# Second experts: slots 32 to 59 join the loop of 512-row slots

**Profiler page.** The page is one execution under the profiler, slowest core; times in us unless marked ns, Lnnn a source line. Parts: engine busy times, 40 slices in busy tenths (PEclk is TensorE's granted clock), DMA queues, the critical chain, the costliest instruction groups (busy, mean ns, idle before and its releaser), DMA issues. The chain is left out here.

```text
span 2054.7 us, 37634 instructions
## 1 busy us (share of the span) xinstructions
PE 1876.6 (91%) x12098; PEld 1414.8 (69%) x12098; DVE 1483.0 (72%) x3283; ACT 1229.3 (60%) x1870; POOL 1046.4 (51%) x1229
## 2 busy tenths in 40 slices
PE   7999999992899999999789999998988699998895
PEld 6998889992788888888435445444443488887863
DVE  5777877863566666667489898898988466765659
ACT  4444444430566666666587887887777167776730
POOL 3356665553234333334465676676743457777730
PEclk9999999995899999999799999999999799999998
DMA  8455434313555554556324223222421076555669
GB/s 312 151 182 186 168 143 144 148 45 109 162 185 185 190 174 174 177 182 224 121 76 135 96 73 114 78 76 95 131 73 37 26 247 198 176 163 156 175 230 349
DMA packets 136792, 311.56 MB, mean 152 GB/s; under 512 B 36030, under 2 KB 66976, under 8 KB 132576
## 3 DMA queue, kind: packets, MB, share of 16 engines
q1 hardware_dynamic: 106144, 267.69, 38.5%
q0 software_dynamic: 30528, 42.37, 5.9%
HBM read 202.59 MB, written 147.56 MB: 170 GB/s over the span
## 5 line engine op out<-in xcount | busy, mean ns | idle before, releaser
L2066 DVE TENSOR_TENSOR c_att<-c_p_s,adj 128x1024 f32<-128x1024 f32 x256 | 300.4, 1215 | 60.2 <-PE c_p_s L1607 60.2
L1883 ACT ACTIVATE c_att<-c_att 128x1024 f32<-128x1024 f32 x256 | 268.8, 1056 | 119.4 <-DVE c_att L2066 112.3
L1183 POOL DMA_INDIRECT moe_y<-b_y,b_goal x144 | 165.2, 1147 | 317.4 <-DVE b_y L1242 282.4
L2428 POOL DMA_INDIRECT moe_y<-adj,d_goal x236 | 239.9, 1017 | 104.0 <-issue 61.4
L222 PE MATMUL b_p_y<-b_w2h,b_hh 128*128 128x256 f32 x576 | 169.0, 293 | 8.5 <-DVE b_hl L228 6.1
L659 POOL DMA_INDIRECT moe_in<-a_xn,a_rows x128 | 141.5, 1105 | 57.6 <-issue 28.6
L228 DVE TENSOR_TENSOR b_hl<-b_ht,b_hh 128x512 fp32r<-128x512 f32 (+1 forms) x160 | 101.6, 639 | 84.7 <-ACT b_ht L1397 84.6
L223 PE MATMUL b_p_y<-b_w2l,b_hh 128*128 128x256 f32 x576 | 160.8, 279 | 0.0
L224 PE MATMUL b_p_y<-b_w2h,b_hl 128*128 128x256 f32 x576 | 160.7, 279 | 0.0
L1566 POOL DMA_INDIRECT moe_in<-c_xn,c_rows x128 | 131.1, 1025 | 50.7 <-issue 36.9
L1620 PE MATMUL c_p_o<-c_att,c_xp 128*32 128x512 f32 x1024 | 140.3, 621 | 6.1 <-ACT c_att L1883 3.9
(11 more groups left out here) (290 smaller groups left out, 5632.7 us busy)
## 6 DMA issues: line engine op xcount, KB each, us to landing
b_w<-in_moe_w SPq DMA_DIRECT2D x80, 512.0 KB, 5.0
moe_in<-b_zeros SPq DMA_DIRECT2D x65, 520.0 KB, 10.9
adj<-in_adj SPq DMA_DIRECT2D x32, 1024.0 KB, 5.6
d_xin<-moe_in SPq DMA_DIRECT2D x38, 520.0 KB, 3.7
b_xin<-moe_in SPq DMA_DIRECT2D x32, 520.0 KB, 5.4
c_g<-moe_y SPq DMA_DIRECT2D x32, 512.0 KB, 6.1
moe_y<-c_zeros SPq DMA_DIRECT2D x32, 512.0 KB
d_w<-in_moe_w SPq DMA_DIRECT2D x64, 256.0 KB
```

The lines of the kernel that those rows point to most:

```text
L1183: pool.indirect_dma_start(out=m["moe0_y"], out_offset=bass.IndirectOffsetOnAxis(ap=goal[:, h, t:t + 1], axis=0), in_=y[:, h, t, :], in_off ...
L1883: act.activation(part, part, ACT.Tanh).then_inc(att_ready, 1)
L2066: dve.tensor_tensor(att[:, u % 2, 2 * c:2 * c + 2, :], p_s[:, 2 * c:2 * c + 2, :], adj[:, h, u % T, :].unsqueeze(1).broadcast_to([P, 2, N] ...
L2428: pool.indirect_dma_start(out=m["moe1_y"], out_offset=bass.IndirectOffsetOnAxis(ap=goal[0:n, j, t:t + 1], axis=0), in_=y[0:n, j, t, :], in ...
```

**Timings so far.**

| | before |
|---|---|
| time, median of 3 runs | 2055.59 us (2054.6 to 2056.4) |
| the profiled execution's own time | 2056.52 us |
| its span in the trace | 2054.7 us |
| TensorE matmul busy | 1876.6 us (91%) |
| VectorE busy | 1483.0 us (72%) |
| ScalarE busy | 1229.3 us (60%) |
| GpSimd busy | 1046.4 us (51%) |
| scatters of the second experts (L2428) | 236, 239.9 us busy |

**Reference program.**

```python
def _L1_ffn_ref(x, gate_w, w1, w3, w2, sw1, sw3, sw2):
    E, K, D, H, NSH, ROUTE_SCALE, CAP = 64, 2, 256, 128, 2, 2.5, 512
    ...
    top_scores, top_idx = jax.lax.top_k(scores, K)
    ...
    flat_e = top_idx.reshape(-1)
    x_pairs = jnp.repeat(xf, K, axis=0)
    ...
    buf = jnp.zeros((E, CAP, d), dtype=xf.dtype).at[flat_e, pos].set(x_pairs, mode='drop')
    h = jax.nn.silu(jnp.einsum('ecd,edh->ech', buf, w1)) * jnp.einsum('ecd,edh->ech', buf, w3)
    y = jnp.einsum('ech,ehd->ecd', h, w2)
    ...
    routed = (y_pairs.reshape(-1, K, d) * top_scores[..., None].astype(xf.dtype)).sum(axis=1)
    shared = jax.nn.silu(xf @ sw1) * (xf @ sw3) @ sw2
    return (shared + routed).reshape(bs, slen, d)
```

**Patch.** The loop over groups of four slots runs to group 15 instead of group 8, so it takes slots 4 to 59 instead of 4 to 31, and slots 2 to 59 all have 128 x 4 = 512 rows. Slots 60 to 63 stay straight code with shapes by rank.

```diff
-FULL_QUADS = 8
+FULL_QUADS = 15
...
 def slot_shape(s):
-    if not isinstance(s, int) or s < FIXED:
+    if not isinstance(s, int) or s < DEEP1 * FULL_QUADS:
         return P, T
     most = min(CAP, 2 * TOK // (s - FIXED + 1))
     tiles = T if most > (T - 1) * P else T - 1
     return 16 * -(-most // (16 * tiles)), tiles
```

**After the run.** The kernel now needs 1.5% more time.

The changed kernel takes 2084.79 us (median of 6 runs, 2079.74 to 2090.5) against 2055.09 us for the kernel before (6 runs, 2049.94 to 2056.58). The ratio is 1.0149, with a 95% interval of 1.0128 to 1.0169: slower, by more than was forecast.

What follows compares the result with a forecast made beforehand. TensorE was taken to bound 512-row slots: 28 slots at 5.34 us make 149.5 us instead of 130.0 us, 19.5 us more, passing whole to the end. Forecast 2075.5 us, slower by 0.97%, range 2069.5 to 2080.5.

Steps and rivals of the forecast that it cites:

- The pace of a 512-row slot, 5.34 us by TensorE: Second experts: TensorE bounds a 512-row slot at 5.34 us, so slots 32 to 59 take 149.5 us.
- The room before: Kernel before, result copy of slot 31 to that of slot 59: put at 130.0 us, so the change adds 19.5 us.
- Four scatters still just fit under 5.34 us: GpSimd in slots 32 to 59: four scatters a slot at 1.30 us each stay within TensorE's 5.34 us.
- The 153 us: Slots 32 to 59 if scatters take 1.37 us each, as in the loop's later part: 153 us, 23 us more.
- Slots 60 to 63 keep their shapes: Last four slots, straight code behind the loop: shapes unchanged, and no added time was forecast for them.
- The tail follows TensorE: Shared expert starts when the last slot is done; sums wait only 1.3 us for loads, so the shift comes through whole.

**Why the prediction of 2075.5 us was too low.**

The main cause of the measured 29.7 us has two halves. At TensorE's pace for 512 rows the 28 slots from 32 to 59 take 148.3 us, where they took 133.9 us before, which is 14.4 us. The fourth scatter, which every one of these slots now needs, makes GpSimd fall behind, and the wait for its scatters to land costs the rest: 7.5 us in slots 32 to 59, and 7.5 us from slot 59 to the shared expert, in the four short slots behind. With the fourth scatter of slots 44 to 59 left out and every column kept, the kernel took 2069.55 us with slots 32 to 59 in straight code, against 2078.4 us there with all scatters, and 2073.48 us with them in loops, against 2084.8 us for the change.

- **The pace of a 512-row slot, 5.34 us by TensorE: right.** Where scatters don't hold them up, slots run at 5.34 us, in the loop and outside it. Only the last of the 28 is shorter, 4.08 us where no scatter held it up, as TensorE does the narrower up projection of slot 60 in it. So the 28 slots at this pace are 148.3 us and not the forecast's 149.5 us.
- **The room before: read one slot off.** The forecast took the result copy at 1953.81 us for slot 59's, and so 130.0 us for the 28 slots. It is slot 58's; slot 59's begins at 1957.66 us, and the stretch was 133.9 us. (By the same slip slots 44 to 59 were put at 4.16 us each; they took 70.4 us, 4.4 us each.) TensorE's pace was thus worth 14.4 us and not 19.5 us. The run with full columns and three scatters from slot 44 on bears the size out: these 28 slots took 148.6 us. The slip hid 5.1 us of the errors below.
- **"Four scatters still just fit under 5.34 us": this step failed.** In slots 44 to 59 of the changed kernel GpSimd issued 64 in 89.93 us, 1.41 us each or 5.6 us a slot. At their shortest they do fit, but with only 0.2 us to spare a slot, and a lag is then hardly made good. Up to slot 28 they come in step, until GpSimd pauses once (timeline of GpSimd in the changed kernel: start us, us, instruction, idle time before it):

```profile
1808.09 0.98 POOL L2428 DMA_INDIRECT moe_y<-adj,d_goal  x1 [0.30 <-issue]
1809.47 0.98 POOL L2428 DMA_INDIRECT moe_y<-adj,d_goal  x1 [0.40 <-ACT adj L2390]
1812.46 0.98 POOL L2428 DMA_INDIRECT moe_y<-adj,d_goal  x1 [2.01 <-issue]
```

At their closest, scatters follow each other every 1.29 us, 5.15 us for four, so 0.2 us a slot could be won back. From the pause to slot 61 GpSimd runs without a break, and later in the loop it needs more than that (the same timeline, with VectorE beside it):

```profile
1880.37 0.17 DVE L2477 COPY d_goal<-d_xin 128x4 uint32<-128x4 uint32 x1 [2.50 <-DMA moe_y<-adj,d_goal]
1880.45 0.68 DVE L228 TENSOR_TENSOR d_hl<-d_ht,d_hh 128x512 fp32r<-128x512 f32 x1
1880.67 1.32 POOL L2428 DMA_INDIRECT moe_y<-adj,d_goal  x1 [0.30 <-issue]
...
1882.18 1.02 DVE L228 TENSOR_TENSOR d_wl<-d_w,d_wh 128x512 fp32r<-128x512 f32 x2
...
1882.29 1.43 POOL L2428 DMA_INDIRECT moe_y<-adj,d_goal  x1 [0.30 <-issue]
...
1884.03 0.98 POOL L2428 DMA_INDIRECT moe_y<-adj,d_goal  x1 [0.30 <-issue]
...
1885.31 0.98 POOL L2428 DMA_INDIRECT moe_y<-adj,d_goal  x1 [0.30 <-ACT adj L2390]
...
1886.60 1.14 POOL L2428 DMA_INDIRECT moe_y<-adj,d_goal  x1 [0.30 <-issue]
...
1887.93 1.02 DVE L228 TENSOR_TENSOR d_wl<-d_w,d_wh 128x512 fp32r<-128x512 f32 x2
...
1888.04 1.43 POOL L2428 DMA_INDIRECT moe_y<-adj,d_goal  x1 [0.30 <-issue]
```

Here four scatters take 1888.04 - 1882.29 = 5.75 us and set the slot's pace: VectorE's copy of targets waits 2.50 us for scatters to land, its subtractions follow at once, and each time a scatter issued beside them takes 1.43 or 1.32 us and not 0.98 us. That the two engines keep each other in that step is read from the timeline; no run moved them apart or took the pause away. So slots 32 to 59 took 155.8 us and not 148.3 us, 7.5 us of lag. The 153 us that the forecast named for a slower GpSimd came nearer, but by luck: its 1.37 us a scatter was read in a stretch where GpSimd waited for ScalarE's copy once a slot, and shows TensorE's pace and the pause.

The kernel before has the same pause and falls behind too: at slot 42 the first scatter starts 5.2 us behind the result copy. But its slots of three scatters make the lag good, and at slot 50 it is 1.40 us, as ahead of the pause (1.38 us; timelines of the kernel before):

```profile
1812.12 0.98 POOL L2428 DMA_INDIRECT moe_y<-adj,d_goal  x1 [2.01 <-issue]
...
1920.94 0.85 ACT L2390 ACTIVATE adj<-d_p_y 112x512 f32<-112x512 f32 x2
...
1922.34 0.95 POOL L2428 DMA_INDIRECT moe_y<-adj,d_goal  x1 [0.43 <-issue]
```

The change gives these slots a fourth scatter and so takes the relief away: at slot 59 the first scatter starts 5.5 us behind the copy (1985.32 and 1979.86 us).

- **"Slots 60 to 63 keep their shapes", so nothing was added for them: this step failed, by 7.5 us.** The short slots behind inherit the queue of the long ones. VectorE waits there for the scatters of slot 58, TensorE runs dry for 3.4 us, and then works at the lower of its two clock levels (timeline of VectorE, then windows with the columns of the page: 0.50 is half of full speed, 1.2 GHz):

```profile
1988.86 0.17 DVE L2477 COPY d_goal<-d_xin 96x3 uint32<-96x3 uint32 x1 [5.29 <-DMA moe_y<-adj,d_goal]
```

```profile
1986.00:1989.40 3.40, 0.06 (x1) 0.00 (x0) 0.54 (x3) 0.46 (x2) 2.48 (x4) 0.88 0.98 321
1989.40:1995.00 5.60, 5.09 (x21) 4.77 (x21) 2.41 (x6) 1.91 (x5) 4.38 (x5) 0.50 0.89 340
1995.00:1999.00 4.00, 3.62 (x16) 3.34 (x17) 1.24 (x4) 1.40 (x3) 2.77 (x4) 0.52 0.03 4
1999.00:2005.00 6.00, 6.00 (x18) 2.89 (x17) 0.69 (x1) 1.85 (x4) 4.48 (x6) 1.00 0.03 3
```

With targets and result buffers of their own, these slots took 12.2 us to the shared expert and not 19.4 us, so the wait for buffers is shown to be the cause. The time fell by less, from 2084.8 to 2081.0 us with overlapping intervals, as the sums then wait for the last scatters.

- **The tail follows TensorE: right.** The shared expert starts 29.7 us later and the span is 29.0 us longer.
- **Two bounds lie close together, so neither alone explains the loss.** The shrunk shapes with a fourth scatter in slots 44 to 59 took 2079.68 us: that scatter alone brings about what the wider columns and the scatter bring together in straight code (2078.4 us). So the two halves above don't add up as costs of their own. Left open is why the loop stays in this slow step (5.75 us a slot above) for more slots than straight code, some 6 us between the two forms; even with the loop unchanged slots 32 to 59 took 155.8, 155.0 and 159.8 us in three profiles.

**What to carry to other kernels.**

When two engines need nearly the same time for a step (here 5.34 and 5.15 us), the slack between them is the number to forecast with: a lag that follows one pause of 2 us can then live on for dozens of steps. Ask which steps work such a lag off, and whether the change takes them away. Count what a larger step adds on every engine, and look at the short steps behind it, which inherit the queue through the buffers that they reuse. And fix by counting which step a row belongs to before it goes into a sum.

**What the runs showed of the hardware.**

- In all eight profiles of this study GpSimd pauses 2.0 to 2.3 us ahead of the 114th indirect DMA of each of the four stages that issue them: 2.10, 2.26, 2.07 and, with the second experts, 2.01 us in the changed kernel. What it does there was not tried.
- A scatter that starts 0.1 us behind the start of VectorE's weight subtraction, which reads both operands from SBUF, takes 1.43 us (1882.29 and 1888.04 us above). In the kernel before, a scatter at 1783.71 us that starts while VectorE subtracts with one operand in PSUM takes 0.98 us. In the eight profiles 265 of this stage's 1968 scatters took over 1.1 us, and every one of them overlaps a subtraction with both operands in SBUF; the 599 that overlap none took at most 1.00 us. The Trainium skill, "SBUF — State Buffer", section "Who interferes with whom", says that a VectorE instruction with two SBUF inputs contends with a GpSimd instruction that reads SBUF; the traces agree with that by these numbers, though no run here moved the two apart.
- After 3.4 us in which TensorE was all but idle, its granted clock was 0.50 for the next 5.6 us, while it was busy 5.09 us of them, and 0.52 for 4.0 us more; from 1999 to 2005 us it was back at 1.00.
